# Routed FFN behind attention: the pairs' x transposed by a DMA inside SBUF instead of by TensorE

**Profile.** How to read it: one execution, slowest core, us unless ns; L and a number is a source line. 1 busy time by engine, 2 the same in 40 slices (tenths; PEclk the granted TensorE clock), 3 DMA queues, 4 the chain that set the end, 5 groups by cost and what they waited for, 6 DMA issues and landing times.

```text
span 238.0 us, 6074 instructions
## 1 busy us (share of the span) xinstructions
PE 217.4 (91%) x1791; PEld 202.0 (85%) x1791; DVE 172.2 (72%) x739; ACT 147.3 (62%) x359; POOL 151.1 (63%) x184
## 2 busy tenths in 40 slices
PE   6979999999999999969999999999999999999800
PEld 2758999999998899759999999999999999999700
DVE  5889999789799984826789976667666676656600
ACT  2567899789979899675544555445554455534300
POOL 6342778787878777774677765556655566567430
PEclk9999999999999999999999999999999999999975
DMA  6999983333343349976986676555553656666100
GB/s 163 278 295 377 311 282 132 138 131 139 120 149 124 143 149 335 381 286 246 334 273 168 203 212 174 159 159 172 150 157 109 177 165 181 157 202 202 62 0 0
DMA packets 33854, 45.19 MB, mean 190 GB/s; under 512 B 3979, under 2 KB 27791, under 8 KB 33824
## 3 DMA queue, kind: packets, MB, share of 16 engines
q1 hardware_dynamic: 26736, 27.82, 40.7%
q0 software_dynamic: 6368, 16.85, 19.4%
q10 hardware_dynamic: 720, 0.14, 0.4%
HBM read 24.39 MB, written 20.86 MB: 190 GB/s over the span
## 4 chain that ended last, share of the span: by engine, by line
PE 71%; DVE 11%; DMA 5%; ACT 3%; issue 3%; POOL 2%; SPq 1%; POOLq 1%; DVEq 0%
PE bank L1035 23%; PE bank L1017 6%; PE bank L1018 6%; PE bank L1019 6%; PE bank L914 4%; PE bank L929 4%; PE bank L923 4%; PE bank L937 3%; PE bank L998 3%; PE bank L949 2%; PE bank L951 2%; PE bank L950 2%; PE bank L928 2%; PE bank L904 2%; DMA out_dram<-rows 2%
## 5 line engine op out<-in xcount | busy, mean ns | idle before, releaser
L426 POOL DMA_INDIRECT out_dram<-rows x71 | 69.1, 973 | 44.2 <-DVE rows L815 29.5
L414 POOL DMA_INDIRECT sorted_rows<-rows,place x64 | 63.6, 993 | 21.7 <-issue 20.2
L1035 PE MATMUL bank<-w_sb,hidden 128*128 x568 | 69.8, 275 | 0.0
L1035 PEld LDWEIGHTS bank<-w_sb,hidden 128*128 128x128 f32 x568 | 66.5, 192 | 0.1
L512 ACT ACTIVATE hidden<-bank,h_scale 128x512 f32<-128x512 f32 x64 | 42.9, 687 | 8.4 <-PE bank L1019 8.4
L520 ACT ACTIVATE tanh_y<-bank 128x256 f32<-128x256 f32 (+1 forms) x39 | 14.2, 364 | 43.8 <-PE bank L1035 43.8
L1017 PE MATMUL bank<-xs_hi,w_hi 128*128 128x256 f16 x128 | 34.9, 273 | 2.3 <-ACT hidden L512 1.8
L1019 PE MATMUL bank<-xs_hi,w_lo 128*128 128x256 f16 x128 | 34.9, 273 | 0.0
L1018 PE MATMUL bank<-xs_lo,w_hi 128*128 128x256 f16 x128 | 34.9, 273 | 0.0
L803 DVE SCALAR_TENSOR_TENSOR y_gate<-tanh_y,bank 128x256 f32<-128x256 f32 (+1 forms) x39 | 15.5, 397 | 25.4 <-ACT tanh_y L520 25.0
L791 DVE TENSOR_SCALAR xs_hi<-bank 128x256 f16<-128x256 f32 x32 | 13.6, 424 | 11.5 <-PE bank L998 11.3
(11 more groups left out here) (163 smaller groups left out, 442.4 us busy)
## 6 DMA issues: line engine op xcount, KB each, us to landing
rows<-sorted_rows SPq DMA_DIRECT2D x32, 386.0 KB, 4.0
sorted_rows<-pad_row SPq DMA_DIRECT2D x9, 386.0 KB, 7.1
rows<-in_L_attn_X_dram SPq DMA_DIRECT2D x6, 512.0 KB, 7.2
w_all<-in_L_ffn_W_dram SPq DMA_DIRECT2D x1, 2048.0 KB, 10.8
w_sb<-in_L_ffn_W_dram SPq DMA_DIRECT2D x4, 512.0 KB, 10.4
rows<-in_L_ffn_W_dram SPq DMA_DIRECT2D x7, 256.0 KB, 3.3
rows<-sorted_rows SPq DMA_DIRECT2D x7, 193.0 KB, 2.6
out_dram<-rows POOLq DMA_INDIRECT x71
```

The lines of the kernel that those rows point to most:

```text
L414: pool.indirect_dma_start(out=buf[:, :], in_=rows[:, t, :], in_offset=None, out_offset=bass.IndirectOffsetOnAxis(ap=place[:, t:t + 1], axi ...
L426: pool.indirect_dma_start(out=out_rows, in_=tile_in[:, k % RC, h, 0:D], in_offset=None, out_offset=bass.IndirectOffsetOnAxis(ap=tile_in[:, ...
L1035: last = pe.matmul(DOWN[s][:, h * D:(h + 1) * D], own_h, w2_sb[:, c, bass.ds(own[k], D)], start=(c == 0), stop=(c == HC - 1))
```

**Starting point.**

- median of 3 runs: 239.59 us
- the profiled execution, its own time: 239.71 us
- its span in the trace: 238.0 us
- TensorE matmul busy: 217.4 us (91%)
- VectorE busy: 172.2 us (72%)
- ScalarE busy: 147.3 us (62%)
- GpSimd busy: 151.1 us (63%)
- mean granted TensorE clock: 0.982
- DMA moved: 45.19 MB, mean 190 GB/s
- chain that ended last, share of TensorE: 71%

**Task.**

```python
x  = X                                     # (32, 256, 128) float32: 8192 tokens
xn = layernorm(x)
s  = causal_attention(xn, Wq, Wk, Wv)      # per batch of 256 tokens
# FFN with one of 8 experts per token
e  = argmax(xn @ Wg + bg)
h  = gelu(xn @ W1[e])                      # 128 -> 512
y  = h @ W2[e]                             # 512 -> 128
out = x + s * silu(y)
```

**Change tried.** For pairs 3 to 31, VectorE splits the normalised x by rows into float16 parts (`split_rows`, from `tile_in`, two items ahead), and ScalarE issues one DMA per pair that transposes the four 128x128 parts from `parts` to `xsT` inside SBUF (128 KB; three buffers of each). Pairs 0 to 2 and the singles go through TensorE as before. `RC`, the number of places for read-back items, goes from 8 to 10.

```diff
-    RC = 8
+    RC = 10
...
+    TURNED = 3
+    def by_pe(k):
+        return k < TURNED or single(k)
+    def pe_no(k):
+        return sum(by_pe(j) for j in range(k))
+    def dma_no(k):
+        return k - pe_no(k)
...
-        xs_hi = sb("xs_hi", [P, 2, T], F16)
-        xs_lo = sb("xs_lo", [P, 2, T], F16)
+        parts = sb("parts", [P, 3, 4, P], F16)
+        xsT = sb("xsT", [P, 3, 4, P], F16)
...
+        def turns(k):
+            return sum(not by_pe(j) for j in range(k % 3, k + 1, 3))
...
+            def turn(k):                                    # ScalarE
+                act.wait_ge(parts_ready, dma_no(k) + 1)
+                act.wait_ge(up_done, gelus(k - 2))
+                act.dma_start_transpose(xsT[:, k % 3, :, :],
+                                        parts[:, k % 3, :, :].rearrange("p c t -> p (c t)")
+                                        ).then_inc(x_turned[k % 3], 16)
...
                 if item(i) is not None:
                     gelu(item(i))
+                if item(i, -2) is not None and not by_pe(item(i, -2)):
+                    turn(item(i, -2))
...
+            def split_rows(k):                              # VectorE
+                dve.wait_ge(in_loaded[k % RC], 16 * (k // RC + 1))
+                if dma_no(k) >= 3:
+                    dve.wait_ge(x_turned[k % 3], 16 * turns(k - 3))
+                x = tile_in[:, k % RC, :, XN:XN + D]
+                hi, lo = (parts[:, k % 3, 2 * j:2 * j + 2, :] for j in range(2))
+                dve.tensor_scalar(hi, x, XN_SCALE, None, ALU.mult).then_inc(parts_hi_ready, 1)
+                dve.reciprocal(inv[:, k % RC, :], tile_in[:, k % RC, :, SUM]).then_inc(inv_ready, 1)
+                dve.wait_ge(parts_hi_ready, dma_no(k) + 1)
+                dve.scalar_tensor_tensor(lo, x, XN_SCALE, hi, ALU.mult, ALU.subtract).then_inc(parts_ready, 1)
...
+                if item(i, -2) is not None and not by_pe(item(i, -2)):
+                    split_rows(item(i, -2))
                 if item(i, 2) is not None:
                     gate(item(i, 2))
-                if item(i, -1) is not None:
+                if item(i, -1) is not None and by_pe(item(i, -1)):
                     split_xs(item(i, -1))
...
             def up(k):                                      # TensorE
-                pe.wait_ge(xs_ready, k + 1)
+                if by_pe(k):
+                    pe.wait_ge(xs_ready, pe_no(k) + 1)
+                else:
+                    pe.wait_ge(x_turned[k % 3], 16 * turns(k))
...
-                if after is not None:
+                if after is not None and by_pe(after):
...
                     xsT_of(after)
```

More of the change, by code:

```diff
@@ L70, in routed_block @@
     SLOT = [s for s, _ in STEPS]
-    ITEM = [None] * 3 + [k for _, k in STEPS] + [None]
+    ITEM = [None] * 3 + [k for _, k in STEPS] + [None] * 2
     def item(i, lag=0):
         return ITEM[i - lag + 3]
+    TURNED = 3
[5 more added lines that the diff above has]
+        return k - pe_no(k)
     def single(k):
@@ L254, in routed_block @@
         xs_hi_ready = sem("xs_hi_ready")
+        parts_hi_ready = sem("parts_hi_ready")
+        parts_ready = sem("parts_ready")
+        x_turned = [sem(f"x_turned{i}") for i in range(3)]
         xs_ready = sem("xs_ready")
@@ L785, in split_xs @@
                 s = k % 2
-                dve.wait_ge(xsT_done, k + 1)
+                dve.wait_ge(xsT_done, pe_no(k) + 1)
                 if single(k):
@@ L790, in split_xs @@
                     return
-                dve.tensor_scalar(xs_hi[:, s, :], XST[:, 0:T], XN_SCALE, None, ALU.mult).then_inc(xs_hi_ready, 1)
+                hi, lo = (xsT[:, k % 3, 2 * j:2 * j + 2, :].rearrange("p h t -> p (h t)") for j in range(2))
+                dve.tensor_scalar(hi, XST[:, 0:T], XN_SCALE, None, ALU.mult).then_inc(xs_hi_ready, 1)
                 dve.reciprocal(inv[:, k % RC, :], tile_in[:, k % RC, :, SUM]).then_inc(inv_ready, 1)
                 dve.wait_ge(xs_hi_ready, k + 1)
-                dve.scalar_tensor_tensor(xs_lo[:, s, :], XST[:, 0:T], XN_SCALE, xs_hi[:, s, :], ALU.mult,
+                dve.scalar_tensor_tensor(lo, XST[:, 0:T], XN_SCALE, hi, ALU.mult,
                                          ALU.subtract).then_inc(xs_ready, 1)
+            def split_rows(k):
[8 more added lines that the diff above has]
+                dve.scalar_tensor_tensor(lo, x, XN_SCALE, hi, ALU.mult, ALU.subtract).then_inc(parts_ready, 1)
             def gate(k):
@@ L995, in xsT_of @@
                 if k >= 1:
-                    pe.wait_ge(xs_ready, k)
+                    pe.wait_ge(xs_ready, pe_no(k))
                 for h in range(1 if single(k) else 2):
@@ L1016, in up @@
                     lo = w1_lo[:, c, bass.ds(own[k], P)]
-                    pe.matmul(h, hi, xs_hi[:, s, :], start=True, stop=False)
-                    pe.matmul(h, hi, xs_lo[:, s, :], start=False, stop=False)
-                    last = pe.matmul(h, lo, xs_hi[:, s, :], start=False, stop=True)
+                    x_hi, x_lo = xsT[:, k % 3, 0:2, :], xsT[:, k % 3, 2:4, :]
+                    pe.matmul(h, hi, x_hi, start=True, stop=False)
+                    pe.matmul(h, hi, x_lo, start=False, stop=False)
+                    last = pe.matmul(h, lo, x_hi, start=False, stop=True)
                     if c % 2:
```

**Estimate beforehand.** It took TensorE to bound the kernel between the attention stage and the singles: 239.6 - 6.4 (29 x 0.22) = 233.2 us, put at 233.8 because the first and last pairs may not profit fully; range 231.5 to 249.

**After the run.** The kernel now needs 4.0% more time.

The changed kernel takes 253.11 us (median of 4 executions, 248.64 to 254.58) where the kernel before takes 240.02 us on the same chip (median of 4, 239.58 to 240.72). The ratio is 1.040, with a 95% interval of 1.034 to 1.046: slower. The ratio rests on the two shorter executions (248.64 and 251.71 us); the execution shown here is one of the two longer ones, 254.5 us with a span of 252.6 us, so its rows account for 14.6 us of span more than before, not for 13.1 us.

A forecast was written before the change was run, and what follows sets the result against it.

The forecast's parts named there:

- what TensorE saves: Pairs between attention and singles: removing TensorE's transposes saves 0.22 us in each of 29 pairs, 6.4 us.
- the lead: From ScalarE's issue, about 187.9 us, to the product needing it two pairs later, 192.53 us: about 4.6 us.
- issue and landing take "3 to 4 us": Transposing DMA: 2.1 us for 128 KB by plain loads' line, likelier 3 to 4 with engines 0.57 busy.
- this just fits: Issue and landing of 3 to 4 us stay within about 4.6 us; at 5.1 us the gain is gone.
- The prediction's own rival: Transposes' small pieces crowd loads; issue and landing take 6 us, 13 us lost, 252 us; slower overall had chance 0.37.

**Why the prediction was wrong.**

**The main cause.** The transposes land too late for a lead of two items, because they share the DMA engines with the loads and stores. Ten of the 29 landed after TensorE needed them and cost 14.9 us of waiting; the clock, which fell to half with the two longest waits, cost 4.2 us more (two pairs took 5.66 and 4.74 us instead of 3.10). Against the 6.4 us gained on TensorE that makes a slower kernel: 253.11 us instead of 240.02. With the transposes issued three items ahead instead of two the time fell to 243.96 us (ratio to the kernel before 1.014, where the change has 1.040) and no wait was left after 153 us. With two items ahead but most bytes of the later pairs' loads left out, TensorE waited 0.42 us for the later transposes, where it had waited 8.9 us after 150 us. With the DMA transposes beginning only at pair 16 and three items ahead, no wait for one was left and the kernel was faster than before, 237.53 us.

**Right: what TensorE saves.** The prediction took from the trace that the transposes hold TensorE for 0.22 us in each pair and that this lies on the path that sets the end. Where nothing waits, a pair takes 3.10 us instead of 3.31. With no wait for a transpose left (three items ahead, from pair 16 on) the kernel took 237.53 us where the kernel before took 239.71: 2.2 us, against 16 x 0.22 = 3.5; the ratio's interval, 0.980 to 0.995, means 1.3 to 4.7 us and holds it. In its trace the 16 pairs gain 3.50 us; a fall of the clock near 106 us, before the first transpose, took 1.5 us of them.

**Right: the lead.** The prediction put the time from a transpose's issue to its use, two pairs later, at 4.6 us. Transposes that came in time were used 4.62 us after their issue.

**The step that failed: that issue and landing take "3 to 4 us" and "this just fits".** It drew a line through the landings of plain loads, 2.6 us for 193 KB and 4.0 for 386 KB, and added something for a busy DMA. Two things were wrong with that. The usual landing was too low: in the two kernels whose DMA transposes begin with pair 13 the profile gives a median of 4.2 us, of the 15 transposes whose landing it tells, which leaves 0.4 us of the lead. And a median was the wrong measure: what counts is how often a landing exceeds 4.6 us. Ten of 29 did, and the seven of them that lie on the chain that ended last took 5.6 to 9.4 us. The trace of the kernel before had shown such a spread for the very loads that the line went through (386 KB, `tile_in` from `sorted_rows`):

```profile
DMA to landing us min/median/max: 2.9/4.0/7.0
```

The transposes' own bytes were few: their queue is busy only 9.5% of the span on 16 engines (with a few small transfers in it). But the traffic is uneven: in windows around the two longest waits the DMA share is about 1, from 134.8 to 150 us, where TensorE waited for none, it is 0.49, and the mean that the prediction read was 0.57. The prediction's own rival, transposes and loads in each other's way, 6 us from issue to landing for each and 252 us in the end, named the right cause; that its time comes so near is luck in part. Its sum was not what happened: not every pair lost 0.45 us, but a third of them lost about 1.5 us each, and the clock, which is no term of the prediction's sums, lost 4.2 us.

The Trainium skill, "DMA: Bandwidth & Descriptors", section "Issuing engines are not separate DMA queues", says that transfers started by ScalarE, SyncE or GpSimd run on the same 16 engines and interleave. The traces agree: the loads' median landing went from 4.0 to 4.8 us, and with most of the later loads' bytes gone the later transposes' lateness went too.

**Not in the prediction: the early stretch.** About 6.1 of the 14.9 us of waits came before 130 us, where row stores, pads and first loads already keep the DMA engines busy (share 0.87 from 110 to 130 us in the kernel before). There the transposes hurt even when nobody waits for them: issued beside the kernel before, with their result unused, they brought it to 247.3 us. In the one trace of that, a load landed after 8.76 us, and TensorE's wait for it with the clock's fall cost 3.9 us; another 1.5 us went before the first transpose, and from 150 us on nothing was lost. What the longer executions lost was not seen. And an earlier lead does not help there: with three items ahead a store landed after 11.23 us, and VectorE stood 8.4 us before a split whose load had to follow it.

**Not in the prediction: reading ahead meets the order of VectorE.** A split that is put ahead in VectorE's program waits for a load that may not have been issued yet, and the gate and split of earlier pairs stand behind it. With three items ahead and the DMA transposes beginning with pair 13, that one wait (3.88 us, TensorE 3.76 us) took back nearly all of the 4.2 us that 19 pairs gain, and the clock that fell behind it took 1.7 us more; the kernel took 241.87 us. Beginning with pair 16 it was gone.

**The ten places** did nothing by themselves: the kernel before with ten took 240.5 us, ratio 0.996 to 1.004.

What stays open: why the landings spread as they do at one DMA share is not shown; three items ahead were enough after 153 us at shares of about 1. The wide scatter of the changed kernel (248.6 to 254.6 us) is known from one trace of it.

**What to carry to other kernels.**

When work is moved from a full engine to a DMA, compare the lead with the longest landings in the busiest stretch, not with a median at the mean share: a step in order loses the whole excess of each late one, and TensorE's clock may fall behind it. One more item of lead took about 6 us off here (ratio 1.040 to 1.014), with the same transfers on DMA engines that were no emptier. Where an engine works through its program in order, also ask of each step that is put ahead what it now waits for, and begin it only behind the stretch in which its source is late.

**What the runs showed of the hardware.**

A transpose of 128 x 512 float16 inside SBUF kept ScalarE's queue for 1.21 us at its issue (median; up to 2.07). That is more than the 0.37 us that SyncE took to issue a 386 KB load. ScalarE, busy 58% of the span, had room for it: in the trace of the kernel whose transposes begin with pair 16 nothing was lost to it.

A share of 1.0 of the DMA engines did not by itself slow the kernel: with three items ahead TensorE stood not at all from 165 to 210 us at shares of 0.97 to 1.09.

The granted clock was either whole or half (2.4 or 1.2 GHz) at any time in these traces. It fell during or shortly after each wait of 2.5 to 4.2 us that TensorE had before an up step; a wait of 1.8 to 2.1 us was followed by a fall in some traces and not in others. That moves the time of one and the same kernel: in 33 executions of the kernel before, a mean granted clock of 0.970 or 0.971 went with 240.9 to 242.0 us, and 0.977 to 0.984 with 239.2 to 240.6 us, but for one of 242.0 us. For changes below 1% that scatter counts.
